# Scales applied on ScalarE, fp32 projection summed in the bank, first deviations on VectorE, unread products on TensorE ahead of the projection

**Trace summary.** How to read it: one execution, slowest core, us unless ns; L and a number is a source line. 1 busy time by engine, 2 the same in 40 slices (tenths; PEclk the granted TensorE clock), 3 DMA queues, 4 the chain that set the end, 5 groups by cost and what they waited for, 6 DMA issues and landing times.

```text
span 415.3 us, 8257 instructions
## 1 busy us (share of the span) xinstructions
PE 346.5 (83%) x2383; PEld 195.8 (47%) x2383; DVE 262.7 (63%) x722; ACT 194.0 (47%) x453; POOL 183.3 (44%) x338
## 2 busy tenths in 40 slices
PE   0003298779999999999999978999987799998997
PEld 0002095444554555555454577666554354543455
DVE  2999848826555555555555488999877455555184
ACT  1341164344555555555554127999922445552110
POOL 2000300366766666676663107666610666753000
PEclk9999999999999999999999999999976999999899
DMA  7999993049222222323464387920011222331531
GB/s 227 396 255 333 319 266 106 1 139 281 88 97 88 93 90 89 103 85 95 113 186 158 125 333 215 255 59 2 2 47 56 85 82 88 100 95 39 175 106 51
DMA packets 28297, 57.32 MB, mean 138 GB/s; under 512 B 3806, under 2 KB 12734, under 8 KB 28254
## 3 DMA queue, kind: packets, MB, share of 16 engines
q1 hardware_dynamic: 20110, 37.85, 29.7%
q0 software_dynamic: 6528, 17.83, 14.1%
q10 hardware_dynamic: 1616, 1.11, 0.9%
HBM read 44.72 MB, written 12.06 MB: 137 GB/s over the span
## 4 chain that ended last, share of the span: by engine, by line
PE 69%; DVE 16%; issue 5%; ACT 4%; POOL 3%; DMA 2%; DVEq 0%; SPq 0%; ACTq 0%; POOLq 0%
PE bank L1308 22%; PE bank L1337 14%; PE bank L1319 6%; PE bank L1187 6%; PE bank L1299 4%; PE bank L1386 2%; PE bank L1398 2%; PE bank L1226 2%; PE bank L1200 2%; DMA x_sb<-x 2%; ACT arena L669 2%; DVE st L733 1%; DVE x_sb L1025 1%; PE bank L1154 1%; PE bank L1181 1%
## 5 line engine op out<-in xcount | busy, mean ns | idle before, releaser
L1308 PE MATMUL bank<-arena,xT 128*64 x272 | 111.2, 491 | 1.1 <-ACT xT L631 1.1
L1311 PE MATMUL bank<-xn,xT 128*64 128x384 f32 (+1 forms) x272 | 111.2, 491 | 0.0
L516 POOL DMA_INDIRECT xg<-m_xn,tab x68 | 66.2, 973 | 60.6 <-PE bank L1299 30.8
L505 POOL DMA_INDIRECT m_ys<-ysb,dest x68 | 67.2, 988 | 38.9 <-DVE ysb L945 22.4
L1337 PE MATMUL bank<-arena,hT 96*64 (+1 forms) x272 | 70.6, 381 | 2.4 <-DVE hT L931 2.3
L1340 PE MATMUL bank<-xn,hT 96*64 96x256 f32 (+1 forms) x272 | 70.7, 382 | 0.0
L624 ACT ACTIVATE xn<-arena 128x768 f32 (+1 forms) x68 | 56.3, 827 | 22.4 <-issue 22.4
L957 DVE TENSOR_TENSOR hh<-sg,bank 128x192 f32<-128x192 f32 (+1 forms) x71 | 24.8, 349 | 60.3 <-ACT sg L647 60.3
L1337 PEld LDWEIGHTS bank<-arena,hT 96*64 96x64 f32 (+1 forms) x272 | 34.7, 135 | 39.7 <-issue 29.3
L631 ACT ACTIVATE xT<-bank 128x256 f32<-128x256 f32 x71 | 27.2, 384 | 48.1 <-PE bank L1299 47.9
L925 DVE COPY xn<-arena 96x512 f32 (+1 forms) x68 | 29.2, 430 | 23.4 <-issue 23.4
(11 more groups left out here) (182 smaller groups left out, 564.9 us busy)
## 6 DMA issues: line engine op xcount, KB each, us to landing
arena<-w_gu SPq DMA_DIRECT2D x3, 3456.0 KB, 20.1
arena<-w_dn SPq DMA_DIRECT2D x3, 1728.0 KB, 26.5
arena<-m_ys SPq DMA_DIRECT2D x8, 512.0 KB, 6.5
arena<-w_gu SPq DMA_DIRECT2D x2, 1408.0 KB
m_xn<-xn SPq DMA_DIRECT2D x2, 1024.0 KB, 7.6
arena<-m_ys SPq DMA_DIRECT2D x8, 256.0 KB, 3.5
arena<-w_dn SPq DMA_DIRECT2D x2, 704.0 KB
arena<-w_gu SPq DMA_DIRECT2D x1, 1152.0 KB, 11.1
```

The lines of the kernel that those rows point to most:

```text
L505: nc.gpsimd.indirect_dma_start(out=ys_d[L.name], out_offset=bass.IndirectOffsetOnAxis(ap=dest[:, s:s + 1], axis=0), in_=ysb[:, s % BUFS, : ...
L516: nc.gpsimd.indirect_dma_start(out=xg[:, b, :], out_offset=None, in_=xn_d[L.name], in_offset=bass.IndirectOffsetOnAxis(ap=d["tab"][:, s:s ...
L1308: T.matmul(bank[2 + s % 2][0:BLOCK, 0:2 * J2], xT[:, s % 2, c, 0:BLOCK], arena[:, bass.ds(off + c * 2 * J2, 2 * J2)], start=(c == 0), stop ...
L1311: return T.matmul(bank[2 + s % 2][BLOCK:P, 0:2 * J2], xT[:, s % 2, c, BLOCK:P], gu2[:, s % 2, cols], start=(c == 0), stop=(c == C - 1), ti ...
```

**Starting point.**

- median of 3 runs: 417.14 us (416.56 to 417.24)
- profiled execution, its own time: 417.1 us
- its span in the trace: 415.3 us
- PE busy: 346.5 us (83%)
- DVE busy: 262.7 us (63%)
- ACT busy: 194.0 us (47%)
- POOL busy: 183.3 us (44%)

**Task.**

```python
def quant_dequant_act_1x128(x):      # per token and block of 128 columns
    amax = max(abs(xb)); safe = maximum(amax, 1e-4)
    q = (xb * (448 / safe)).astype(float8_e4m3fn)
    return q.astype(float32) * (safe / 448)
def quant_dequant_weight_128x128(w): # per block of 128 x 128, with 1e-6
    ...
x = x + einsum('emk,enk->emn', quant_dequant_act(_layernorm(x)), quant_dequant_weight(ctx))
x = x + routed_ffn_top4_of_32(_layernorm(x)) + shared_ffn   # router = layernorm(x) @ router_w.T
x = x + cross_attention(_layernorm(x), ctx, ctx)
x = x + routed_ffn_top2_of_8(_layernorm(x)) + shared_ffn
```

**Patch.** ScalarE now multiplies the rounded context and the rounded x by their scales, in fp32 and in place. The bf16 copies are gone: x is turned in fp32, two tiles to a bank, and copied to two buffers. The projection is in fp32, both blocks of the contraction are summed in one bank, four banks are in use, and VectorE adds a tile to x in one operation. The largest values and scales of x are taken in two halves, between which the context is rounded. The statistics of each tile follow its addition, and VectorE forms the deviations of both halves. TensorE runs 14 products of the identity with itself into a bank that is not read, after the second scaled block of the context.

```diff
 # GpSimd
-            pool.wait_ge(stats_ready, 1)
-            inverse_deviation(nc.gpsimd, link, range(h), 1.0)
-            link(nc.gpsimd.tensor_tensor(nmr[:, 0:h], mv[:, 0:h, 0], rstd[:, 0:h], ALU.mult))
-            nc.gpsimd.tensor_scalar(nmr[:, 0:h], nmr[:, 0:h], -1.0, None, ALU.mult).then_inc(ln_ready, 1)
 # ScalarE
-            act.wait_ge(rin_ready, 1)
+            def scaled(block_of, scale, done):
+                nc.scalar.activation(block_of, block_of, ACT.Copy, scale=scale).then_inc(done, 1)
+
+            for i in range(2):
+                act.wait_ge(rin_ready, i + 1)
+                for a in range(8 * i, 8 * i + 8):
+                    scaled(v_x[:, a * P:(a + 1) * P], rin_x[:, a:a + 1], xs_ready)
+            act.wait_ge(wq_ready, 1)
             for a in range(16):
...
+                scaled(v_c[:, a * P:(a + 1) * P], safe_c[:, a:a + 1], wf_ready)
             for i in range(2):
-                act.wait_ge(xqT_done, i + 1)
-                nc.scalar.activation(xqT[:, 4 * i:4 * i + 4].rearrange("p t k m -> p (t k m)"),
-                                     bank[i][:].bitcast(BF16), ACT.Copy).then_inc(xqT_sb, 1)
+                act.wait_ge(xq_ready, i + 1)
+                for a in range(8 * i, 8 * i + 8):
+                    scaled(v_x[:, a * P:(a + 1) * P], amx[:, a:a + 1], xf_ready)
+                for j in range(2):
+                    act.wait_ge(xqT_done, 2 * i + j + 1)
+                    nc.scalar.activation(xqT[i][:, 2 * j:2 * j + 2]..., bank[j][:], ACT.Copy).then_inc(xqT_sb, 1)
 # VectorE
+            for i in range(2):
+                a, b = 8 * i, 8 * i + 8
+                dve.wait_ge(ln1_done, NT // 2 * (i + 1))
+                link(V.tensor_reduce(amx[:, a:b], xn16[:, a:b], AX.X, ALU.max, apply_absolute_value=True))
...
+                V.tensor_scalar(rin_x[:, a:b], rin_x[:, a:b], FP8_MAX, None, ALU.mult).then_inc(rin_ready, 1)
+                if i == 0:
+                    link(V.tensor_tensor(v_c, v_c, c_c, ALU.add))
+                else:
+                    V.tensor_tensor(v_c, v_c, c_c, ALU.subtract).then_inc(wq_ready, 1)
             for i in range(2):
...
-                V.tensor_tensor(qx[:, i * n:(i + 1) * n], v, c, ALU.subtract).then_inc(xq_ready, 1)
+                V.tensor_tensor(v, v, c, ALU.subtract).then_inc(xq_ready, 1)
             for t in range(NT):
                 dve.wait_ge(xp_done, t + 1)
-                for k in range(C):
-                    for n in range(C):
-                        ins = V.scalar_tensor_tensor(... scalar=dq[:, t, k, n:n + 1] ...)
-                if t == NT // 2:
-                    dve.wait_ge(x1_ready, NT // 2)
-                    statistics(range(NT // 2)).then_inc(stats_ready, 1)
+                V.tensor_tensor(x_sb[:, t, :], x_sb[:, t, :], bank[4 + t % 4][:, 0:H], ALU.add).then_inc(x1_ready, 1)
+                dve.wait_ge(x1_ready, t + 1)
+                ins = V.bn_stats(st[:, t, :], x_sb[:, t, :])
+                if t == NT // 2 - 1:
...
+                    inverse_deviation(V, link, range(NT // 2), 1.0)
+                    negated_means(0, NT // 2, ln_ready)
 # TensorE
+            def turn_quantised(pair):
+                pe.wait_ge(xf_ready, 4 * (pair + 1))
+                if pair >= 2:
+                    pe.wait_ge(xqT_sb, pair - 1)
+                for a in range(4):
+                    ins = T.transpose(bank[pair % 2][:, a * P:(a + 1) * P], v_x[...], ident[:])
+                ins.then_inc(xqT_done, 1)
+            def project(pair):
+                pe.wait_ge(xqT_sb, pair + 1)
+                pe.wait_ge(wf_ready, 4 * (pair + 1))
+                for t in (2 * pair, 2 * pair + 1):
+                    if t >= 4:
+                        pe.wait_ge(x1_ready, t - 3)
+                    for k in range(C):
+                        ins = T.matmul(bank[4 + t % 4][:, 0:H], xqT[t // 4][:, t % 4, k, :], w_q[:, pair, k, :],
+                                       start=(k == 0), stop=(k == C - 1))
                     ins.then_inc(xp_done, 1)
+            pe.wait_ge(wf_ready, 2)
+            unread(14)
+            turn_quantised(0)
+            turn_quantised(1)
+            project(0)
+            turn_quantised(2)
+            project(1)
+            turn_quantised(3)
+            project(2)
+            project(3)
```

More of the change, by code:

```diff
@@ L117, in mk_xattn_ffn @@
         rin_x = sb("rin_x", [P, 16])
-        dq = sb("dq", [P, NT, C, C])
         small = {L0.name: {}, L1.name: {}}
@@ L156, in mk_xattn_ffn @@
         c_c, at = part(at, NB * C * H)
-        wq, at = part(at, NB * C * H // 2)
         assert at <= W_COLS
-        wq = wq.bitcast(BF16).rearrange("p (b k n) -> p b k n", b=NB, k=C)
+        w_q = v_c.rearrange("p (b k n) -> p b k n", b=NB, k=C)
         v_x = xn[:].rearrange("p t h -> p (t h)")
@@ L165, in mk_xattn_ffn @@
         assert all(2 * L.gu + 2 * H <= NT * H for L in (L0, L1))
-        qx = ysb[:].rearrange("p s h -> p (s h)").bitcast(BF16)
-        xqT = xg[:].rearrange("p s h -> p (s h)").bitcast(BF16).rearrange("p (t k m) -> p t k m", t=NT, k=C)
+        xqT = [b[:].rearrange("p t (k m) -> p t k m", k=C) for b in (xg, ysb)]
+        assert NT == 2 * BUFS
         L1_SCRATCH_AT, BACK_AT = 24000, 30000
@@ L251, in mk_xattn_ffn @@
         amc_ready, amcT_done, diag_ready, amb_done = (sem(n) for n in ("amc_ready", "amcT_done", "diag_ready", "amb_done"))
-        rin_ready, xs_ready, wq_ready, xq_ready, xqT_done, xqT_sb, xp_done, x1_ready = (
-            sem(n) for n in ("rin_ready", "xs_ready", "wq_ready", "xq_ready", "xqT_done", "xqT_sb", "xp_done", "x1_ready"))
+        rin_ready, xs_ready, wq_ready, wf_ready, xf_ready, xq_ready, xqT_done, xqT_sb, xp_done, x1_ready = (
+            sem(n) for n in ("rin_ready", "xs_ready", "wq_ready", "wf_ready", "xf_ready", "xq_ready", "xqT_done", "xqT_sb", "xp_done", "x1_ready"))
         rows_home = [sem(f"rows_home{i}") for i in range(4)]
@@ L469, in _ @@
                 ins.then_inc(consts, 1)
-            h = NT // 2
-            pool.wait_ge(stats_ready, 1)
-            inverse_deviation(nc.gpsimd, link, range(h), 1.0)
-            link(nc.gpsimd.tensor_tensor(nmr[:, 0:h], mv[:, 0:h, 0], rstd[:, 0:h], ALU.mult))
-            nc.gpsimd.tensor_scalar(nmr[:, 0:h], nmr[:, 0:h], -1.0, None, ALU.mult).then_inc(ln_ready, 1)
             def early_shared(L):
@@ L528, in deviations @@
                 a, b = tiles[0], tiles[-1] + 1
-                pool.wait_ge(stats_ready, i + 2)
+                pool.wait_ge(stats_ready, i + 1)
                 inverse_deviation(nc.gpsimd, link, tiles, SCALE if asked else 1.0)
@@ L555, in _ @@
                 normalise(t, ln1_done)
-            act.wait_ge(rin_ready, 1)
+            def scaled(block_of, scale, done):
[5 more added lines that the diff above has]
+            act.wait_ge(wq_ready, 1)
             for a in range(16):
-                block_of = v_x[:, a * P:(a + 1) * P]
-                nc.scalar.activation(block_of, block_of, ACT.Copy, scale=rin_x[:, a:a + 1]).then_inc(xs_ready, 1)
+                scaled(v_c[:, a * P:(a + 1) * P], safe_c[:, a:a + 1], wf_ready)
             for i in range(2):
-                act.wait_ge(xqT_done, i + 1)
-                nc.scalar.activation(xqT[:, 4 * i:4 * i + 4].rearrange("p t k m -> p (t k m)"),
-                                     bank[i][:].bitcast(BF16), ACT.Copy).then_inc(xqT_sb, 1)
+                act.wait_ge(xq_ready, i + 1)
[3 more added lines that the diff above has]
+                    act.wait_ge(xqT_done, 2 * i + j + 1)
+                    nc.scalar.activation(xqT[i][:, 2 * j:2 * j + 2].rearrange("p t k m -> p (t k m)"), bank[j][:],
+                                         ACT.Copy).then_inc(xqT_sb, 1)
             def router_copies(L, pairs):
@@ L779, in _ @@
             link(V.tensor_tensor(ctx16, ctx16, rin_c[:].unsqueeze(2).broadcast_to([P, 16, P]), ALU.mult))
-            power_of_two(c_c, v_c)
-            dve.wait_ge(ln1_done, NT)
+            link(power_of_two(c_c, v_c))
             xn16 = v_x.rearrange("p (a n) -> p a n", n=P)
[L784 to L794, removed]
+            for i in range(2):
+                a, b = 8 * i, 8 * i + 8
+                dve.wait_ge(ln1_done, NT // 2 * (i + 1))
+                link(V.tensor_reduce(amx[:, a:b], xn16[:, a:b], AX.X, ALU.max, apply_absolute_value=True))
+                link(V.tensor_scalar(amx[:, a:b], amx[:, a:b], ACT_EPS, None, ALU.max))
+                link(V.reciprocal(rin_x[:, a:b], amx[:, a:b]))
+                V.tensor_scalar(rin_x[:, a:b], rin_x[:, a:b], FP8_MAX, None, ALU.mult).then_inc(rin_ready, 1)
[3 more added lines that the diff above has]
+                    V.tensor_tensor(v_c, v_c, c_c, ALU.subtract).then_inc(wq_ready, 1)
             n = NT * H // 2
@@ L800, in _ @@
                 link(V.tensor_tensor(v, v, c, ALU.add))
-                V.tensor_tensor(qx[:, i * n:(i + 1) * n], v, c, ALU.subtract).then_inc(xq_ready, 1)
-                if i == 0:
```

(44 more changed lines are left out.)

**Effect.** The kernel now needs 1.3% less time.

The changed kernel takes 413.12 us (median of 6 runs, 412.02 to 415.87) against 417.94 us for the kernel before in the same series (median of 6, 416.56 to 419.86). The ratio is 0.9874, 95% interval 0.9849 to 0.9900: 5.3 us or 1.3% faster.

The account below looks back on a forecast made before the run. From about 20 to 65 us one chain over VectorE, ScalarE and TensorE was taken to bound the kernel, ending in layer-norm statistics and router products. 417.1 - 4.4 (router products earlier) - 0.8 (clock) gives 411.9 us, range 409.3 to 414.6.

Parts of the forecast that it names:

- The total: Whole kernel: 417.1 less 4.4 at the router products less 0.8 for the clock gives 411.9 us, range 409.3 to 414.6.
- The quantised x comes no earlier: Before the projection: the change does not bring quantised x earlier, as VectorE keeps the same element work up to 37.5 us.
- The times of the steps: Scalings to second layer norm: scalings end 37.1, projection pairs 42.5, first half at 46.1, second about 52.0 against 53.8 us.
- TensorE waits ready for the second half: Second layer norm's router: TensorE now waits, so turning and 16 router products (3.6 us) end near 58.2, 4.4 us earlier.
- The unread products fall into idle time and cost nothing: TensorE: unread products cost nothing; with denser fp32 work they may raise the clock earlier, 0 to 2 us, counted as 0.8.
- the small term for the clock: TensorE: a higher clock level reached earlier brings 0 to 2 us more, counted as 0.8.
- The way to a slower time: Projection: ScalarE work queuing ahead makes statistics 2 us later than before, about 419 us; slower given 0.06.

**Why the prediction was right, and where its parts were wrong.**

The main cause of the gain: the router products of the second layer norm end 4.2 us earlier, at 58.46 us instead of 62.64, because the deviations of both halves of the tiles are ready earlier. VectorE adds a tile to x in one operation of 0.42 us where four scaled ones took 1.25 us, and this leaves it room to form the first half's deviations itself: the first half (tiles 0 to 3) is normalised from 45.96 instead of 50.79 us, and the second half's deviations are there at 51.85 instead of 53.80. TensorE is then done with the first half's router products and waits, where before it worked on them until 57.2 us. The rest of the gain goes with TensorE's clock.

An early first half alone is not enough. With only the statistics and deviations moved to VectorE in the kernel before, the first half came 4.0 us earlier but the second 2.2 us later, and the time did not fall (ratio 1.0024, interval 0.9999 to 1.0050). The unread products alone gave nothing either (1.0005, 0.9980 to 1.0030). The new scaling and projection, with plain additions and the statistics behind each, gave 1.0 us by themselves (0.9976, 0.9950 to 1.0002); on top of them VectorE's deviations brought 2.1 us, the unread products 2.3 us, and both 4.3 us. Taken out of the full change, the unread products cost 2.2 us and VectorE's deviations 2.0 us; each of these four differences is known to about 1.5 us either way. All together give 5.3 us (0.9874). No run separates the plain additions from the fp32 projection that makes them possible; their part is read from the rows.

- **The total.** The forecast was a gain of 5.2 us, a time of 411.9 us within 409.3 to 414.6; the gain was 5.3 us by the ratio, 4.8 us by the medians, and the median 413.12 us. 0.8 of the 1.2 us between the two times is that the kernel before took 417.94 us in this series and not 417.14.
- **The quantised x comes no earlier.** Right: VectorE's last rounding ends at 37.67 us, 37.50 before.
- **The times of the steps: ScalarE's first eight scalings end near 37.1 us, the two projection pairs for the first half near 42.5, deviations of the first half at 46.1, of the second at 52.0.** Measured 37.3, 42.2, 45.9 and 51.85. That the later ones agree so well is in part luck, as said under the unread products below.
- **TensorE waits ready for the second half, and its router products end near 58.2 us.** Right: 58.46, with TensorE idle from 50.5 to 53.0. It rests on the first half being early. With the first half's deviations put back on GpSimd the second half was ready sooner, 50.1 us, and yet the router products were read 1.7 us later, as TensorE was still in the first half's, at its lower clock level (3.46 instead of 1.96 us), and the kernel lost 2.0 us.
- **"The unread products fall into idle time and cost nothing; they and the denser fp32 work may bring the higher level earlier, for 0 to 2 us more. I count 0.8."** This is the step that missed. That they cost nothing held nearly: where they ran longest (6.3 instead of 5.1 us) they held the first turn back by 0.8 us and the first half by 0.2. But taking them out cost 2.2 us. Behind the router the profiles differ by 1.4 us, where 0.8 was counted: in the changed kernel the shared products run at the higher level from 62 us on, without the unread products from 71. That part is not shown to be theirs: with them in place and only the first half's deviations on GpSimd, the level also rose near 71 us and the same 1.4 us were missing. What is theirs by the rows lies ahead of the router: 0.7 us of the 4.2 gained there, which I had given to VectorE and the order of work alone, were the clock's: without the unread products the eight turns take 2.19 us, where the changed kernel needs 0.66 for each four, the first projection pair 2.57 instead of 1.98, and the deviations come 0.74 us later. My projection was summed about 0.5 us too short for the lower level (42.5 us; it ended at 43.0 without the unread products, after taking off that profile's late start of 0.7 us), and this and the small term for the clock nearly cancelled.
- **The way to a slower time,** ScalarE's 32 more scalings queued ahead of the projection, did not come about. ScalarE is on the chain that ended last from 30 to 37 us, but by 42.7 us all four tiles of the first half are added.

The change of level is visible in the changed kernel: 16 router products take 1.96 us at 48.6 us with a granted clock of 1.00, and 3.54 us at 54.9 us with 0.50. The Trainium skill, TensorE: Matmul & The Clock Gate, section "What's actually happening", says that throttled is the default state and that activity releases it; with 14 unread products ahead the real work began at the higher level, and without them it did not, so the runs agree. What stays open is the later rise, at 62 us in the changed kernel and near 71 us without the unread products or with GpSimd's deviations. In these profiles 1.4 us go with it, and no run isolates what sets it. From the last router products to the first expert product it took 25.5 us in the profiled execution of the changed kernel, the fastest of its six, and 26.9 us in the kernel before and in three of the other kernels; how often the changed kernel gets the shorter time is not known.

**What to carry to other kernels.**

Parts of a change that are worth nothing on the old kernel can be worth 2 us each once another part is in: here work moved to VectorE paid only once its additions had become cheap, and unread products paid where real work followed closely on TensorE and not where TensorE went idle behind them. Price a stage for both clock levels of TensorE before summing, and ask which level each term stands on. Where work comes in two halves over one engine, look at which half frees that engine last; making the other half earlier brought nothing here. When parts of a gain hang on when a clock level changes, take more than one profile before pricing them.

**What the runs showed of the hardware that was not expected.**

- The clock can fall while TensorE works without a pause. With ten unread products right behind the first half's 16 router products, TensorE was busy through 50 to 52 us, and the granted clock was 0.81 in the first microsecond and 0.50 in the second. In the kernel without unread products it fell in the same microsecond (0.77, then 0.50), in the middle of these router products (3.17 us instead of 1.96).
- It can also stay low through 13 us of busy TensorE: in the kernel before, TensorE worked without a pause from 52.0 to 65.3 us, and the shared products after it still took twice their later time (2.77 us for four at 69.3, 1.46 us at 74.4).
- The granted clock of a profile can read 1.00 where durations show the lower level, as in the kernel before from 62 to 72 us (1.00, beside the 2.77 us just named); the same operation at two places tells.
- The same unread products, released at the same time, took 5.1 us in one execution and 6.3 us in two others, of kernels that do not differ up to there. They reached their faster pace near 34 us in the one and near 37 us in the others, so the clock rose at different moments.
